# Window attention behind a group norm: parts of x one half strip further ahead, and image statistics taken by quarters

## The chip, the cores and the metric

One core of a Trainium2 chip runs the kernel. The metric is the time of one execution in device microseconds, the median of several runs; lower is better. The engines are TensorE (PE in the profile, its weight loads PEld), VectorE (DVE), ScalarE (ACT), GpSimd (POOL) and SyncE (SP), which here only issues DMAs. Each has its own queue of instructions, worked off in order; they meet through semaphores.

## The reference

x has 8 images of 128 channels and 224 x 224 pixels, in float32. Each image is normalised in 32 groups of 4 channels, the normalised image goes through an attention in windows of 7 x 7 pixels, and the result is added to x:

```python
def _gn(v, G=32, eps=1e-5):
    g = v.reshape(B_, G, C_ // G, H_, W_)
    m = jnp.mean(g, axis=(2, 3, 4), keepdims=True)
    s = jnp.var(g, axis=(2, 3, 4), keepdims=True)
    return ((g - m) / jnp.sqrt(s + eps)).reshape(v.shape)
...
Q, K, V = (conv1x1(xn, w) for w in (wq, wk, wv))     # 128 -> 64 channels
attn = softmax(einsum('nqc,nkc->nqk', Qw, Kw) * 64 ** -0.5)   # windows of 49 tokens
ow = einsum('nqk,nkc->nqc', attn, Vw)
y = conv1x1(ow, wo)                                  # 64 -> 128 channels, scaled and shifted per channel
x = x + y
```

So the mean and the variance of a whole image are needed before any of its pixels can be normalised.

## The kernel before, in words

An image is 32 strips of 7 rows; 8 strips make a group (`STRIPS`), 4 groups an image (`TG`). Half a strip, 16 windows, is an octet; a group is 16 octets, and the whole run 512. A step works on several octets at once, each in another stage. Constants named LEAD say how many octets ahead of the step's number k a stage works:

- ACT normalises octet k + 11 (`XN_LEAD`, L581) from the strip `xs` into `xn`.
- POOL rounds xn of octet k + 10 to float16 (`xh`, L278) and computes the rest `xl` = xn - xh of octet k + 9 (`SPLIT_LEAD`, L272). In each step it does xl, then xh, then `pnorm`, the probabilities of octet k + 7 times the reciprocal of their sums (L285).
- TensorE projects octet k + 8 to queries and keys (L670, `qk_ps`), as three products of the float16 parts, then to values (L670, `v_ps`); then come the scores of octet k + 7 (L718), the attention of k + 5 (L736), the output of k + 4 (L750), and the transposes of the probabilities of k + 6 (L678).
- ACT copies queries and keys (L590), values (L609) and the attended block (L616), normalises, takes exponents (L594) and copies the transposed probabilities (L601), in this order.
- DVE takes the maximum of the scores of octet k + 7 (L390), subtracts it (L397), adds up the exponents (L403), takes the reciprocal `rinv` (L409), and adds x to the two halves of the output of octet k + 4 (L420).

The order on every engine is written out by hand in `step`; `body` writes out the 16 steps of a group, and loops (`Fori`) run over groups and images. The buffers `xn`, `xh` and `xl` hold 4 octets each (`RING`). An octet is normalised only when the values of the octet 4 before it are done, which frees its place in all three.

The statistics of the next image are taken while this one is worked on: DVE reads each strip of the image after this a second time, through a ring of 4 buffers `st`, one pair of `bn_stats` (L358) per step between the maximum and the subtraction, and behind the subtraction. Each `bn_stats` leaves a record of 6 numbers; `stats` holds the 32 x 4 records of an image, each in a place of its own. In the first step of an image's last group, behind the maximum, `group_statistics` (from L361) aggregates all 128 records at once (`bn_aggr`, L369, into `moments`), then averages over the 4 channels of each norm group by transposes and reductions (`group_mean`, L340), adds the spread of the channels' means to the variance, and takes a reciprocal root by three Newton steps. The links of this chain wait for one another, and `step` lays one link in each of its seven places (`next(between, None)`). The chain ends in `scale_shift` (L379), which writes `gn_next`, scale and shift of the next image; ACT uses them from step 5 on, for the octets that run ahead into the next image. A second, short chain in step 13 (`LATE`) copies them to `gn`.

At the start, DVE takes the first image's statistics before anything else can run: the first group's strips from `xs` between the preparation of the weights, the other three groups' through the ring (a loop, L522), then the whole chain without anything between.

SP loads the strips `xs` and `st` and stores the output, in an order written out by hand: for each strip a store, a load of x, a load for the statistics.

Of the kernel before, what the change touches and what calls it, by code (L numbers as in the profile page):

```python
# [8 lines left out]
ALU = mybir.AluOpType  # L9
# [3 lines left out]
P = 128  # L13
# [32 lines left out]
PROJECT_LEAD = 8  # L46
SPLIT_LEAD = 9
XN_LEAD = 11
TRAIL = PROJECT_LEAD - ATTEND_LEAD
# [9 lines left out]
def build(nc, x, wq, wk, wv, wo, gamma, beta, mean, var, ident, out):  # L59
# [14 lines left out]
    with ExitStack() as ctx:  # L74
# [27 lines left out]
        rinv = [sb(f"rinv{j}", [P, PAIRS]) for j in range(2)]  # L102
        stats = sb("stats", [P, NS, CHUNKS, 6])
        gn = sb("gn", [P, 2])
# [72 lines left out]
        y_done = sem("y_done")  # L177
        y_added = sem("y_added")
        dve_step = sem("dve_step")

# [132 lines left out]
        def _(dve):  # L313
# [26 lines left out]
            def group_mean(dst, src, base):  # L340

                yield from chain(nc.vector.transpose(blocks[:, :], src[:, :]), base)
                yield from chain(nc.vector.tensor_reduce(bsum[:, :],
                                                         blocks[:, :].rearrange("p (a b) -> p a b", b=GN_GROUP),
                                                         AX.X, ALU.add), base)
                yield from chain(nc.vector.tensor_scalar(bmean[:, :].rearrange("p (a b) -> p a b", b=GN_GROUP),
                                                         bsum[:, :].unsqueeze(2).to_broadcast(
                                                             [P, BLK // GN_GROUP, GN_GROUP]),
                                                         1.0 / GN_GROUP, None, ALU.mult), base)
                yield from chain(nc.vector.transpose(dst[:, :], bmean[:, :]), base)  # L350

            def take_stats(g, j, strip, chunks):

                for c in chunks:
                    slot = j % STAT_RING
                    if c == 0:
                        dve.wait_ge(st_loaded[slot], 16 * (2 * (g - 1) + j // STAT_RING + 1))
                    ins = nc.vector.bn_stats(stats[:, strip, c, :], st[slot][:, c * QCOL:(c + 1) * QCOL])  # L358
                    if c == CHUNKS - 1:
                        ins.then_inc(st_used[slot], 1)  # L360

            def group_statistics(b, base):


                for j in range(STAT_RING):
                    dve.wait_ge(st_used[j], 2 * (TG * (b + 1) - 1))
                nc.vector.memset(spread[:, :], 0.0)

                link(nc.vector.bn_aggr(moments[:, 0:2], stats[:, :, :, :].rearrange("p s c v -> p (s c v)")), base)  # L369
                yield from group_mean(gmoments, moments, base)  # L370
                yield from chain(nc.vector.tensor_tensor(newton[:, :], moments[:, 0:1], gmoments[:, 0:1],
                                                         ALU.subtract), base)
                yield from chain(nc.vector.tensor_tensor(spread[:, 0:1], newton[:, :], newton[:, :], ALU.mult), base)
                yield from group_mean(gspread, spread, base)
# [47 lines left out]

            def step(g, k, last=False, stat=None, between=iter(())):
                if there(k + SCORE_LEAD, last):
                    maximum(g, k + SCORE_LEAD)
                    next(between, None)
                if stat is not None:
                    take_stats(*stat[:3], stat[3])
                    next(between, None)
# [3 lines left out]
                if stat is not None:  # L433
                    take_stats(*stat[:3], stat[4])
                    next(between, None)
# [11 lines left out]

            def body(g, strip, last=False, between=None, late=None):

# [4 lines left out]
                for k in range(OCTETS):  # L454
                    if chains.get(k) is not None:
                        between = chains[k]
                    j, c = k // 2, 2 * (k % 2)
                    step(g, k, last, None if strip is None else (g + TG + 1, j, strip + j, [c], [c + 1]), between)

# [61 lines left out]

            with dve.Fori(1, TG) as g:  # L522
                for j in range(STRIPS):
                    take_stats(g, j, g * STRIPS + j, range(CHUNKS))
            links = -steps[0]
# [6 lines left out]
            for j in range(FILL_STRIPS):  # L532
                take_stats(TG, j, j, range(CHUNKS))
            for k in range(-XN_LEAD, 0):
                j = k + XN_LEAD + FILL_STRIPS
                step(0, k, stat=(TG, j, j, [0, 1], [2, 3]) if j < STRIPS else None)
            prologue = steps[0]

            per_image = links + 2

            def last_group(b, strip):

# [14 lines left out]

                body(TG * b + TG - 1, strip, between=early(), late=late())

            with dve.Fori(0, B - 2) as b:  # L560
                with dve.Fori(0, TG - 1) as t:
                    body(TG * b + t, (t + 1) * STRIPS)
                last_group(b, 0)
            with dve.Fori(0, TG - 1) as t:
                body(TG * (B - 2) + t, (t + 1) * STRIPS)
            last_group(B - 2, None)
            with dve.Fori(NG - TG, NG - 1) as g:
                body(g, None)
            body(NG - 1, None, last=True)

# [250 lines left out]
```

## Time and profile before

| | us |
|---|---|
| median of 3 runs | 2494.2 |
| lowest and highest | 2492.2 and 2497.4 |
| the profiled execution | 2496.7 |
| its span, first to last instruction | 2494.9 |
| TensorE busy (PE) | 2333.3 (94%) |
| DVE busy | 1976.6 (79%) |
| ACT busy | 1942.9 (78%) |
| POOL busy | 1662.3 (67%) |

The profile is of one execution. Busy time is the time in which an engine works on at least one instruction; matmuls are pipelined and their ends are modelled, so a busy TensorE can still be late. A wait is told by what released it; "issue" is time in which the engine waited for nothing that the profile shows. Times in a timeline count from the span's start. The mean granted clock of TensorE was 0.992 of full speed.

### The profile page before, as it was taken

To read this page: it belongs to the slowest core of one execution; us is meant where nothing else is said; L and a number is where in the kernel's file an instruction comes from. 1 tells how busy PE (TensorE), PEld (TensorE's weight loads), DVE (VectorE), ACT (ScalarE), POOL (GpSimd) and SP (SyncE) were. 2 spreads that over 40 slices of the span, in tenths; PEclk is the share of its full clock that TensorE was granted. 3 is DMA by queue.
4 is the path that set the end of the run, shared out by engine and by line. 5 is a ranking of instruction groups with operands and counts; after the bars stand their busy time and mean duration, and the time that the engine had idled before them with its cause. 6 is when DMAs were issued, how large, how long until landed. Compare 5 with 4: busy or idle time off the path is not lost.

```text
span 2494.9 us, 139413 instructions
## 1 busy us (share of the span) xinstructions
PE 2333.3 (94%) x57351; PEld 1763.6 (71%) x57351; DVE 1976.6 (79%) x4342; ACT 1942.9 (78%) x3077; POOL 1662.3 (67%) x1546
## 2 busy tenths in 40 slices
PE   0499999999999999999999999999999999999998
PEld 0377767777677776777767777777767777777776
DVE  8878887888878888788887888878887788766666
ACT  0488877888778887888878887788877888788886
POOL 1367766776666776777766776667766777677775
PEclk9999999999999999999999999999999999999999
DMA  9667767666667776677766676667767677444452
GB/s 341 246 236 266 270 233 270 246 264 262 242 258 265 260 264 242 255 265 270 267 236 260 260 265 258 246 257 270 266 236 266 244 263 270 159 176 180 180 179 104
DMA packets 110780, 611.25 MB, mean 245 GB/s; under 512 B 13089, under 2 KB 13409, under 8 KB 110689
## 3 DMA queue, kind: packets, MB, share of 16 engines
q1 hardware_dynamic: 110688, 610.42, 65.5%
q14 instruction: 82, 0.66, 0.1%
q8 instruction: 10, 0.16, 0.0%
HBM read 404.85 MB, written 205.52 MB: 245 GB/s over the span
## 4 chain that ended last, share of the span: by engine, by line
PE 69%; issue 15%; POOL 10%; DVE 3%; ACT 2%; POOLq 0%; SPq 0%; DVEq 0%; ACTq 0%; DMA 0%
PE qk_ps L670 18%; PE y_ps L750 13%; PE v_ps L670 13%; PE pt_ps L678 9%; PE qk_ps L736 8%; PE sc_ps L718 8%; POOL xl L272 7%; POOL xh L278 3%; DVE moments L369 1%; ACT xn L581 1%; ACT prob L594 1%; DVE stats L467 0%; DVE os L420 0%; POOL pnorm L285 0%; ACT qk L590 0%
## 5 line engine op out<-in xcount | busy, mean ns | idle before, releaser
L285 POOL TENSOR_TENSOR pnorm<-prob,rinv 128x392 f32<-128x392 f32 x512 | 433.4, 846 | 740.2 <-DVE rinv L409 740.2
L272 POOL TENSOR_TENSOR xl<-xn,xh 128x784 f16<-128x784 f32 x512 | 835.5, 1632 | 2.1 <-ACT xn L581 1.9
L420 DVE SCALAR_TENSOR_TENSOR os<-y_ps,bias,xs 128x392 f32<-128x392 f32 x1024 | 628.8, 614 | 23.6 <-PE y_ps L750 23.1
L390 DVE TENSOR_REDUCE smax<-sc_ps 128x8 f32<-128x392 f32 x512 | 289.4, 565 | 386.6 <-PE sc_ps L718 373.0
L358 DVE BATCH_NORM_STATS2 stats<-st 128x392 f32 (+1 forms) x992 | 544.1, 558 | 4.6 <-DMA st<-x_dram 4.4
L590 ACT ACTIVATE qk<-qk_ps 128x784 f32<-128x784 f32 x512 | 422.3, 825 | 150.0 <-PE qk_ps L670 135.2
L581 ACT ACTIVATE xn<-xs,gn 128x784 f32<-128x784 f32 x435 | 477.2, 1097 | 64.0 <-issue 64.0
L750 PE MATMUL y_ps<-ot,woT 64*128 64x224 f32 (+1 forms) x4096 | 509.7, 366 | 0.9 <-DVE os L420 0.9
L278 POOL CAST xh<-xn 128x784 f16<-128x784 f32 x512 | 439.5, 858 | 79.8 <-ACT xn L581 79.8
L670 PEld LDWEIGHTS v_ps<-w_hi,xh 128*128 128x128 f16 x4096 | 357.9, 98 | 165.9 <-issue 165.9
L616 ACT ACTIVATE ot<-qk_ps 128x392 f32<-128x392 f32 x512 | 257.1, 502 | 274.1 <-PE qk_ps L736 274.1
L670 PE MATMUL qk_ps<-xh,w_hi 128*64 128x392 f16 x2048 | 359.8, 347 | 102.5 <-POOL xl L272 94.6
L670 PE MATMUL v_ps<-w_hi,xh 128*128 128x64 f16 x4096 | 419.1, 195 | 0.0
L670 PE MATMUL v_ps<-w_lo,xh 128*128 128x64 f16 x4096 | 414.1, 193 | 0.0
L670 PE MATMUL v_ps<-w_hi,xl 128*128 128x64 f16 x4096 | 414.0, 193 | 0.0
L750 PEld LDWEIGHTS y_ps<-ot,woT 64*128 64x128 f32 x4096 | 353.6, 186 | 42.7 <-issue 1.1
L736 PE MATMUL qk_ps<-pt,vt 49*64 49x49 f32 x16384 | 345.8, 221 | 22.4 <-ACT qk L590 20.3
L670 PEld LDWEIGHTS v_ps<-w_lo,xh 128*128 128x128 f16 x4096 | 365.1, 98 | 0.0
L670 PEld LDWEIGHTS v_ps<-w_hi,xl 128*128 128x128 f16 x4096 | 364.8, 98 | 0.0
L403 DVE TENSOR_REDUCE ssum<-prob 128x8 f32<-128x392 f32 x512 | 287.0, 560 | 89.4 <-ACT prob L594 63.5
L670 PE MATMUL qk_ps<-xl,w_hi 128*64 128x392 f16 x2048 | 347.5, 335 | 0.0
L670 PE MATMUL qk_ps<-xh,w_lo 128*64 128x392 f16 x2048 | 347.3, 334 | 0.0
(78 smaller groups left out, 3180.6 us busy)
## 6 DMA issues: line engine op xcount, KB each, us to landing
xs<-x_dram SPq DMA_DIRECT2D x256, 784.0 KB, 5.4
out_dram<-os SPq DMA_DIRECT2D x256, 784.0 KB, 3.7
st<-x_dram SPq DMA_DIRECT2D x248, 784.0 KB, 6.7
id_sb<-ident_dram SPq DMA_DIRECT2D x1, 64.0 KB, 4.0
wo_sb<-wo_dram SPq DMA_DIRECT2D x2, 32.0 KB, 3.5
wq_sb<-wq_dram SPq DMA_DIRECT2D x1, 32.0 KB, 5.5
wk_sb<-wk_dram SPq DMA_DIRECT2D x1, 32.0 KB, 5.0
wv_sb<-wv_dram SPq DMA_DIRECT2D x1, 32.0 KB, 4.6
```

The lines of the kernel that those rows point to most:

```text
L272: nc.gpsimd.tensor_tensor(xl[j][:, w, 0:TOK], xn[j][:, w, :], xh[j][:, w, 0:TOK], ALU.subtract).then_inc(xl_ready, 1)
L278: nc.gpsimd.tensor_copy(xh[j][:, w, 0:TOK], xn[j][:, w, :]).then_inc(xh_ready, 1)
L285: nc.gpsimd.tensor_tensor(pnorm[n % 2][:, :, 0:TOK], prob[n % 2][:, :, :], rinv[n % 2][:, :].unsqueeze(2).to_broadcast([P, PAIRS, TOK]), A ...
L358: ins = nc.vector.bn_stats(stats[:, strip, c, :], st[slot][:, c * QCOL:(c + 1) * QCOL])
L390: nc.vector.tensor_reduce(smax[:, :], scores(), AX.X, ALU.max).then_inc(mqk_done, 1)
L403: nc.vector.tensor_reduce(ssum[:, :], prob[n % 2][:, :, :], AX.X, ALU.add).then_inc(sum_done, 1)
L420: nc.vector.scalar_tensor_tensor(po, y_ps[h][:, 0:QCOL].rearrange("p (i c) -> p i c", i=WIN), bias[:, :], px, ALU.add, ALU.add).then_inc(y ...
L581: nc.scalar.activation(xn[j % XN_RING][:, OW * h:OW * (h + 1), :].rearrange("p w (i j) -> p w i j", j=WIN), xs[j % STRIPS][:, :].rearrange ...
L590: nc.scalar.activation(qk[n % 2][:, :, :], qk_ps[:, :, 0:QCOL], ACT.Copy).then_inc(qk_copied, 1)
L670: last = nc.tensor.matmul(out, stat[s], move[m], start=i == 0, stop=i == 2)
L736: last = nc.tensor.matmul(qk_ps[PAD * h:PAD * (h + 1), a, d * TOK:(d + 1) * TOK], vt[n % RING][rows, HALF * h + d, :], pt[n % 2][rows, HAL ...
L750: last = nc.tensor.matmul(y_ps[h][:, i * QW * WIN:e * QW * WIN].rearrange("p (i w j) -> p i w j", w=QW, j=WIN), woT[rows, :], ot[n % 2][ro ...
```

## The change

Two leads grow by one: ACT normalises octet k + 12 in step k, and POOL computes xl of octet k + 10 and xh of octet k + 11. The fill at the start has a step more. Nothing else moves on these engines.

The statistics of an image are no longer kept as 128 records. `stats` holds the 32 records of one group. In step 0 of each group, behind the maximum, `take_part` aggregates the 32 records that the group before has left (128 x 192 values in place of 128 x 768), waits for the result and copies the two numbers, mean and variance, to a place in `parts`. Ahead of that step DVE waits for the ring's counts (`strips_have_stats`). In the last group of an image the chain begins by adding up the four parts; the spread is summed over the four parts of each channel; the factor in `group_mean` is divided by 4. The chain has 25 links and is laid between the steps by `by_twos`: two links in each place. At the start, the first part is aggregated before the ring's strips, and the loop over the other three groups is written out, each followed by its part.

```diff
@@ -44,8 +44,8 @@
 SCORE_LEAD = 7
 VALUE_LEAD = 8
 PROJECT_LEAD = 8
-SPLIT_LEAD = 9
-XN_LEAD = 11
+SPLIT_LEAD = 10
+XN_LEAD = 12
 TRAIL = PROJECT_LEAD - ATTEND_LEAD
 
 RSQRT_MAGIC = 0x5F3759DF
@@ -100,7 +100,10 @@
         smax = sb("smax", [P, PAIRS])
         ssum = sb("ssum", [P, PAIRS])
         rinv = [sb(f"rinv{j}", [P, PAIRS]) for j in range(2)]
-        stats = sb("stats", [P, NS, CHUNKS, 6])
+        stats = sb("stats", [P, STRIPS, CHUNKS, 6])
+        part_moments = sb("part_moments", [P, 2])
+        parts = sb("parts", [P, TG, 2])
+        part_off = sb("part_off", [P, TG])
         gn = sb("gn", [P, 2])
         gn_next = sb("gn_next", [P, 2])
         moments = sb("moments", [P, BLK])
@@ -176,6 +179,8 @@
         o_copied = sem("o_copied")
         y_done = sem("y_done")
         y_added = sem("y_added")
+        part_done = sem("part_done")
+        part_kept = sem("part_kept")
         dve_step = sem("dve_step")
 
         block = ctx.enter_context(nc.Block())
@@ -346,31 +351,42 @@
                 yield from chain(nc.vector.tensor_scalar(bmean[:, :].rearrange("p (a b) -> p a b", b=GN_GROUP),
                                                          bsum[:, :].unsqueeze(2).to_broadcast(
                                                              [P, BLK // GN_GROUP, GN_GROUP]),
-                                                         1.0 / GN_GROUP, None, ALU.mult), base)
+                                                         1.0 / (GN_GROUP * TG), None, ALU.mult), base)
                 yield from chain(nc.vector.transpose(dst[:, :], bmean[:, :]), base)
 
-            def take_stats(g, j, strip, chunks):
+            def take_stats(g, j, chunks):
 
                 for c in chunks:
                     slot = j % STAT_RING
                     if c == 0:
                         dve.wait_ge(st_loaded[slot], 16 * (2 * (g - 1) + j // STAT_RING + 1))
-                    ins = nc.vector.bn_stats(stats[:, strip, c, :], st[slot][:, c * QCOL:(c + 1) * QCOL])
+                    ins = nc.vector.bn_stats(stats[:, j, c, :], st[slot][:, c * QCOL:(c + 1) * QCOL])
                     if c == CHUNKS - 1:
                         ins.then_inc(st_used[slot], 1)
 
+            def strips_have_stats(g):
+                for j in range(STAT_RING):
+                    dve.wait_ge(st_used[j], 2 * g)
+
+            def take_part(n, part):
+
+                nc.vector.bn_aggr(part_moments[:, :],
+                                  stats[:, :, :, :].rearrange("p s c v -> p (s c v)")).then_inc(part_done, 1)
+                dve.wait_ge(part_done, n + 1)
+                nc.vector.tensor_copy(parts[:, part, :], part_moments[:, :]).then_inc(part_kept, 1)
+
             def group_statistics(b, base):
 
-
-                for j in range(STAT_RING):
-                    dve.wait_ge(st_used[j], 2 * (TG * (b + 1) - 1))
                 nc.vector.memset(spread[:, :], 0.0)
-
-                link(nc.vector.bn_aggr(moments[:, 0:2], stats[:, :, :, :].rearrange("p s c v -> p (s c v)")), base)
+                dve.wait_ge(part_kept, TG * (b + 1))
+                yield from chain(nc.vector.tensor_reduce(moments[:, 0:2], parts[:, :, :].rearrange("p t v -> p v t"),
+                                                         AX.X, ALU.add), base)
                 yield from group_mean(gmoments, moments, base)
-                yield from chain(nc.vector.tensor_tensor(newton[:, :], moments[:, 0:1], gmoments[:, 0:1],
+                yield from chain(nc.vector.tensor_scalar(part_off[:, :], parts[:, :, 0], gmoments[:, 0:1], None,
                                                          ALU.subtract), base)
-                yield from chain(nc.vector.tensor_tensor(spread[:, 0:1], newton[:, :], newton[:, :], ALU.mult), base)
+                yield from chain(nc.vector.tensor_tensor(part_off[:, :], part_off[:, :], part_off[:, :], ALU.mult),
+                                 base)
+                yield from chain(nc.vector.tensor_reduce(spread[:, 0:1], part_off[:, :], AX.X, ALU.add), base)
                 yield from group_mean(gspread, spread, base)
                 yield from chain(nc.vector.scalar_tensor_tensor(gvar[:, :], gmoments[:, 1:2], GN_EPS, gspread[:, 0:1],
                                                                 ALU.add, ALU.add), base)
@@ -420,18 +436,20 @@
                 nc.vector.scalar_tensor_tensor(po, y_ps[h][:, 0:QCOL].rearrange("p (i c) -> p i c", i=WIN),
                                                bias[:, :], px, ALU.add, ALU.add).then_inc(y_added, 1)
 
-            def step(g, k, last=False, stat=None, between=iter(())):
+            def step(g, k, last=False, stat=None, between=iter(()), part=None):
                 if there(k + SCORE_LEAD, last):
                     maximum(g, k + SCORE_LEAD)
+                    if part is not None:
+                        take_part(*part)
                     next(between, None)
                 if stat is not None:
-                    take_stats(*stat[:3], stat[3])
+                    take_stats(*stat[:2], stat[2])
                     next(between, None)
                 if there(k + SCORE_LEAD, last):
                     below_maximum(g, k + SCORE_LEAD)
                     next(between, None)
                 if stat is not None:
-                    take_stats(*stat[:3], stat[4])
+                    take_stats(*stat[:2], stat[3])
                     next(between, None)
                 if there(k + OUTPUT_LEAD, last):
                     residual(g, k + OUTPUT_LEAD, 0)
@@ -445,7 +463,7 @@
                 if there(k + SCORE_LEAD, last):
                     inverse(g, k + SCORE_LEAD)
 
-            def body(g, strip, last=False, between=None, late=None):
+            def body(g, part, more=True, last=False, between=None, late=None):
 
 
 
@@ -455,7 +473,10 @@
                     if chains.get(k) is not None:
                         between = chains[k]
                     j, c = k // 2, 2 * (k % 2)
-                    step(g, k, last, None if strip is None else (g + TG + 1, j, strip + j, [c], [c + 1]), between)
+                    if k == 0 and part is not None:
+                        strips_have_stats(g + TG)
+                    step(g, k, last, (g + TG + 1, j, [c], [c + 1]) if more else None, between,
+                         (g + TG, part) if k == 0 and part is not None else None)
 
             link(nc.vector.memset(moments[:, :], 0.0))
             link(nc.vector.memset(powers[:, :], 1.0))
@@ -519,9 +540,12 @@
             dve.wait_ge(w_split, 3)
             nc.vector.memset(sc_ps[:, :, :], 0.0).then_inc(sc_cleared, 1)
 
-            with dve.Fori(1, TG) as g:
+            take_part(0, 0)
+            for g in range(1, TG):
                 for j in range(STRIPS):
-                    take_stats(g, j, g * STRIPS + j, range(CHUNKS))
+                    take_stats(g, j, range(CHUNKS))
+                strips_have_stats(g)
+                take_part(g, g)
             links = -steps[0]
             for _ in group_statistics(0, 0):
                 pass
@@ -530,15 +554,20 @@
                 pass
 
             for j in range(FILL_STRIPS):
-                take_stats(TG, j, j, range(CHUNKS))
+                take_stats(TG, j, range(CHUNKS))
             for k in range(-XN_LEAD, 0):
                 j = k + XN_LEAD + FILL_STRIPS
-                step(0, k, stat=(TG, j, j, [0, 1], [2, 3]) if j < STRIPS else None)
+                step(0, k, stat=(TG, j, [0, 1], [2, 3]) if j < STRIPS else None)
             prologue = steps[0]
 
             per_image = links + 2
 
-            def last_group(b, strip):
+            def by_twos(links):
+                for n, _ in enumerate(links):
+                    if n % 2:
+                        yield
+
+            def last_group(b, more):
 
 
                 steps[0] = prologue
@@ -555,18 +584,18 @@
                     dve.wait_ge(xn_ready, OCTETS * TG * (b + 1))
                     yield from scale_shift(gn, gn_ready, base)
 
-                body(TG * b + TG - 1, strip, between=early(), late=late())
+                body(TG * b + TG - 1, TG - 1, more, between=by_twos(early()), late=late())
 
             with dve.Fori(0, B - 2) as b:
                 with dve.Fori(0, TG - 1) as t:
-                    body(TG * b + t, (t + 1) * STRIPS)
-                last_group(b, 0)
+                    body(TG * b + t, t)
+                last_group(b, True)
             with dve.Fori(0, TG - 1) as t:
-                body(TG * (B - 2) + t, (t + 1) * STRIPS)
-            last_group(B - 2, None)
+                body(TG * (B - 2) + t, t)
+            last_group(B - 2, False)
             with dve.Fori(NG - TG, NG - 1) as g:
-                body(g, None)
-            body(NG - 1, None, last=True)
+                body(g, None, False)
+            body(NG - 1, None, False, last=True)
 
 
         @block.scalar
```

## Rows read from the trace of the kernel before

**Rows 1.** The page: the chain that ended last, shares of the span by line.
```profile
PE qk_ps L670 18%; PE y_ps L750 13%; PE v_ps L670 13%; PE pt_ps L678 9%; PE qk_ps L736 8%; PE sc_ps L718 8%; POOL xl L272 7%; POOL xh L278 3%; DVE moments L369 1%; ACT xn L581 1%; ACT prob L594 1%; DVE stats L467 0%; DVE os L420 0%; POOL pnorm L285 0%; ACT qk L590 0%
```
**Rows 2.** Windows: stretch, length, busy of PE, PEld, DVE, ACT, POOL; clock; DMA.
```profile
540.60:613.50 72.90, 72.22 (x1796) 54.72 (x1795) 59.42 (x129) 60.68 (x97) 51.68 (x48) 1.00 0.70 264
613.50:692.20 78.70, 72.78 (x1795) 54.93 (x1794) 66.25 (x154) 60.48 (x96) 51.71 (x48) 1.00 0.66 245
692.20:768.00 75.80, 73.77 (x1794) 55.36 (x1795) 59.40 (x131) 60.66 (x96) 51.70 (x48) 0.98 0.68 255
```
**Rows 3.** Timeline of ACT, first and last copy: start, us, instruction [idle before].
```profile
93.44 0.83 ACT L590 ACTIVATE qk<-qk_ps 128x784 f32<-128x784 f32 x1 [3.12 <-PE qk_ps L670]
...
2476.65 0.82 ACT L590 ACTIVATE qk<-qk_ps 128x784 f32<-128x784 f32 x1 [0.65 <-PE qk_ps L670]
```
**Rows 4.** Waits, 540.6 to 613.5: who <- releaser: us, times, longest.
```profile
PEld qk_ps L670 <- issue: 2.2, 8, 0.4
PEld qk_ps L670 <- POOL xl L272: 1.8, 8, 0.3
```
**Rows 5.** Timeline of the weight loads, two projections and the transposes between.
```profile
575.76 0.11 PEld L670 LDWEIGHTS qk_ps<-xh,w_hi 128*64 128x64 f16 x2 [0.41 <-issue]
...
579.73 0.42 PEld L678 LDWEIGHTS pt_ps<-id_sb,pnorm 128*128 128x128 f32 x4 [0.20 <-issue]
580.32 0.11 PEld L670 LDWEIGHTS qk_ps<-xh,w_hi 128*64 128x64 f16 x2 [0.17 <-issue]
```
**Rows 6.** Timeline of POOL, the same stretch.
```profile
573.91 1.63 POOL L272 TENSOR_TENSOR xl<-xn,xh 128x784 f16<-128x784 f32 x1
...
578.36 1.64 POOL L272 TENSOR_TENSOR xl<-xn,xh 128x784 f16<-128x784 f32 x1
579.93 0.86 POOL L278 CAST xh<-xn 128x784 f16<-128x784 f32 x1
```
**Rows 7.** Timeline of DVE, the same stretch.
```profile
574.64 0.55 DVE L397 TENSOR_TENSOR prob<-sc_ps,smax 128x392 f32<-128x392 f32 x1
...
578.36 0.57 DVE L390 TENSOR_REDUCE smax<-sc_ps 128x8 f32<-128x392 f32 x1 [0.89 <-PE sc_ps L718]
```
**Rows 8.** Timeline of ACT, the same stretch.
```profile
575.62 0.62 ACT L594 ACTIVATE prob<-prob,undo 128x392 f32<-128x392 f32 x1
...
577.09 0.83 ACT L590 ACTIVATE qk<-qk_ps 128x784 f32<-128x784 f32 x1 [0.47 <-PE qk_ps L670]
```
**Rows 9.** Timeline of DVE in an image's last group.
```profile
651.82 3.58 DVE L369 BATCH_NORM_AGGREGATE moments<-stats 128x2 f32<-128x768 f32 x1
...
656.05 0.17 DVE L343 TENSOR_REDUCE bsum<-blocks 128x8 f32<-128x32 f32 x1
656.14 0.56 DVE L397 TENSOR_TENSOR prob<-sc_ps,smax 128x392 f32<-128x392 f32 x1
...
664.95 1.44 DVE L338 TENSOR_TENSOR root<-root,newton 128x1 f32<-128x1 f32 x1
...
667.97 0.14 DVE L338 TENSOR_TENSOR root<-root,newton 128x1 f32<-128x1 f32 x1
...
670.42 0.14 DVE L381 COPY gn_next<-root 128x1 f32<-128x1 f32 x1
```
**Rows 10.** Timeline of DVE at the start.
```profile
82.01 0.21 DVE L342 STREAM_TRANSPOSE blocks<-moments 128x32 f32<-128x32 f32 x1
82.26 0.19 DVE L343 TENSOR_REDUCE bsum<-blocks 128x8 f32<-128x32 f32 x1
...
87.04 11.32 DVE L358 BATCH_NORM_STATS2 stats<-st 128x6 f32<-128x392 f32 x24
```
**Rows 11.** Timeline of POOL in the same last group as rows 9.
```profile
664.74 1.63 POOL L272 TENSOR_TENSOR xl<-xn,xh 128x784 f16<-128x784 f32 x1
...
670.14 0.84 POOL L285 TENSOR_TENSOR pnorm<-prob,rinv 128x392 f32<-128x392 f32 x1 [2.97 <-DVE rinv L409]
```
**Rows 12.** Timeline of DVE, first maximum behind an image change.
```profile
1331.24 0.57 DVE L390 TENSOR_REDUCE smax<-sc_ps 128x8 f32<-128x392 f32 x1 [2.79 <-issue]
```

## The prediction, made before the changed kernel was run

> **What bounds the kernel now.** The chain of waits comes first: most of what ends last is TensorE's own work, but POOL's two lines that split x (xl 7%, xh 3%) stand in it, though POOL is busy for 67% only [rows 1]. So TensorE is the engine to fill, and something in the path over POOL makes it late.
>
> The table of windows, cut at the groups of 16 half strips (octets, one step each), shows where. A regular group takes 72.9 us; the one in which the next image's statistics are finished takes 78.7, 5.8 more; the one behind it 75.8, 2.9 more, at a granted clock of 0.98 [rows 2]. The copy of the first octet's queries and keys starts at 93.44 and that of the last at 2476.65: 2383.2 us for 511 steps [rows 3]. 511 x 72.9/16 = 2328, so the seven image changes cost 55 us together; 93 us of start and 18 us of end remain.
>
> Then the waits inside a regular group. Before its 16 projections the weight load sits idle 2.2 + 1.8 = 4.0 us [rows 4]. The least idle time before a projection is 0.17 (580.32); 575.76 has 0.41 [rows 5]. 16 x 0.17 = 2.7, so 1.3 us in each group are real waiting. What for: xl of 573.91 ends at 575.54, and the projection follows 0.22 later; that POOL instruction began behind the norm, which waits for DVE's reciprocal [rows 5, 6]. The path is scores, maximum, exponent, sum, reciprocal, norm, xl, projection, and it spans two steps; TensorE could be faster.
>
> **The change part by part.**
>
> *Leads 10 and 12.* Nothing is added: the same instructions run on POOL and ACT, one octet further on. The projection of an octet needed xl of POOL's step just before its own; now it needs that of two steps before, 4.5 us earlier, so the wait ends early in every regular step. Covered are all steps but the first 8, 5 at each of seven changes and 2 behind each: 512 - 57 = 455, or 28.4 groups; 28.4 x 1.28 = 36 us. What is late next: the transposes, whose norm had ended when xl began at 578.36, for a load at 579.73, 1.3 us later [rows 5, 6]; DVE, idle 0.89 before a maximum [rows 7]; ACT, idle 0.47 before its copy [rows 8]. All these exceed the 0.08 that a step gains. Lower bound: only what the view of waits itself lays on xl, 1.8 - 8 x 0.17 = 0.44 a group, 12.5 us. Upper bound: 38. I take 36, as the excess follows xl's end at a fixed distance. The normalising ACT instruction asks for a values block that the copy before it has already waited for, and the strip of x is asked for 7 steps (32 us) after its load is issued instead of 8, against 5.4 us to landing on the page; SP issues nothing more, in the same order.
>
> *Parts of the statistics.* Each of the 28 groups of images 0 to 6 gets in its first step, behind the maximum, one aggregation of 32 records in place of 128, a wait for it and a copy; 21 of them stand in regular groups. The whole aggregation took 3.58 [rows 9]. A quarter of it is 0.90; with the copy behind its wait (a waiting link follows the one before by 0.25, 82.01 to 82.26 [rows 10]) and less overlap at its ends I take 1.05, as a price by element is nearest to the rows; the ends are 0.5 (one record's own price, 11.32/24 [rows 10]) and 3.8 (a price that doesn't fall with size). Queued behind it on DVE: the subtraction, for which the exponents on ACT wait, and behind these the next copy of queries and keys, for which TensorE's attend block waits. ACT's room is 0.43 between the subtraction's end (575.19) and the exponents (575.62) and 0.47 before that copy, of which a step without the wait of 575.76 keeps some 0.23 [rows 7, 8]; so 1.05 - 0.66 = 0.4 us gets through: 21 x 0.4 = +8.4 us (0 to 65). The reciprocal is 1.05 late, and the transposes have about 1.0 to spare, so they add nothing.
>
> *A port.* DVE's small product at 664.95 lasts 1.44 and ends as POOL's xl of 664.74 does (666.37), where its sister at 667.97 takes 0.14; yet the copy at 670.42 takes 0.14 inside POOL's norm of 670.14 [rows 9, 11]. So a product of two tensors waits for POOL, and a copy of one element doesn't. The Trainium skill (SBUF — State Buffer, section on the two separate sides) says that a DVE instruction with two SBUF inputs, or in a two-port mode, which an fp32 copy within SBUF brings on, is blocked for the whole of a running GpSimd instruction. The trace agrees for two inputs, and not for that copy; by the rule the parts' copies, of two elements, would block as well (rival E), and the sum would be 21 us higher.
>
> *The chain, two links at a time.* In the last group of an image the large aggregation goes (3.58 at once, ahead of the step's subtraction); instead stand the part (1.05) and 25 links, where there were 23, laid in pairs into 13 places: 7 in step 0, 6 in step 1, so the chain ends in step 1 and not in step 3. A link set alone between other work costs 0.09 (656.05 to 656.14 [rows 9]); a pair costs one waiting link more, 0.25 + 0.09, some 0.33. Step 0 thus loses 1.05 + 7 x 0.33 = 3.4 and step 1 2.0, and I add 1.0 for one product that meets xl, as that of 664.95 does. Of 6.4, two steps of DVE's idle time (0.65 each, the 0.89 of [rows 7] less what shorter steps take) and the transposes' 1.0 are taken off: 4.1. The window shows 5.8 now; the gain is 7 x 1.7 = 12 us. Ends: a stall of 1.5 (30 us gained) and of 6.8 (7 lost).
>
> *The group behind an image change.* DVE sits idle 2.79 before its first maximum, by "issue" [rows 12], as its outer loop starts over; that stays. Seven changes at 5.8 make 41 of the 55 us; the groups behind make 14, of which the part that a late xl adds goes: 2 gained (0 to 6).
>
> *The start.* The large aggregation there goes (-3.6), four parts of 1.05 and 0.5 for links come; the stats' waits for their loads cover part of the first three: 0 (-2 to +3). ACT normalises four octets before the first copy, not three, and 28 records instead of 24 stand ahead of the first maximum: these 24 took 11.32 [rows 10], so 1.9 late, half of it hidden as xl no longer follows the first norm: +1 (-1 to +3).
>
> Sum: -36 + 8.4 - 12 - 2 + 0 + 1 = -40.6. The profiled execution took 2496.7 (span 2494.9 and 1.8 around it): 2456.1. It stands 2.5 above the median of the three runs, 2494.2, so 2453.6 as a median, 2454.
>
> **Rivals.**
> (A) *Only a part of the waiting was xl's.* For it: where POOL is not named, half of the idle time before projections is called "issue" [rows 4]. Against: 575.76 is one of these, and it follows xl's end by 0.22. Then 12.5 in place of 36: 2477.
> (B) *Another wait takes xl's place in the regular steps.* Attend waits for ACT's copy in the same step, which starts when the projection ends, idle 0.47 or not [rows 8]. Against: the step from 575.76 to 580.32 takes 4.56 and ends without waiting, so it would be short already. Then 0 in place of 36: 2490, no change.
> (C) *Slower: an aggregation's price doesn't fall with its length.* Place: step 0 of each group. At 3.6 a part, 3.75 - 0.65 = 3.1 us get through 21 times (+65), the seven changes take a us more (+7), the start 3 x 3.6 (+11): -36 + 65 + 7 - 2 + 11 + 1 = +46, 2540. All these terms against the 36 and 2: it decides from about 2.2 us a part. Against: 3.58 for 768 inputs, beside 11.32 for 24 instructions of 392 [rows 9, 10], is time by element, not a fixed price.
> (D) *More is swallowed.* With xl a step ahead only the transposes tie DVE to TensorE; if the parts are hidden wholly and a change stalls for 1.5: -36 - 30 - 6 + 1 = -71, 2423.
> (E) *The part's copy waits for POOL.* In a regular first step it would be ready at about 579.8 and wait for the cast's end at 580.79 [rows 6], 1.0 more behind the same 0.66 of room: 21 x 1.0, 2475. For it: the product of 664.95. Against: the copy of 670.42.
>
> **How the numbers follow.** The forecast (2454, its own range 2441 to 2467) 0.50; A 0.18; D 0.12; E 0.08; B 0.06; C 0.06. 0.2% is 5 us, about what a measurement here can tell from no change. A, D, E and the forecast are faster: 0.88; B within: 0.06; C slower: 0.06. The range takes in D below, and A and E above with a few us on top for a costlier start: 2422 to 2482.
>
> **What would show it.** Leads: a regular step of about 4.47, idle time before projections near 0.17 x 16 in a group, xl ending over 4 us before its projection. Parts: a row of some 0.9 us in each group and a first step some 0.4 longer; a longer copy row that ends with POOL's would show the port. Chain: gn_next written in step 1, the last group some 4 us longer than a regular one. Wrong would be a regular group that still takes 72.9, or aggregations above 2.2 us.

## The result, and the profile after

The changed kernel takes 2459.7 us (median of 4 runs, 2457.6 to 2461.6), the kernel before 2493.2: ratio 0.9865, 95% interval 0.9847 to 0.9883. The forecast was 2454, its range 2422 to 2482.

The page of the changed kernel, its span, busy times and chain (the lines that answer to [rows 1]):

```profile
span 2459.8 us, 138862 instructions
...
PE 2323.0 (94%) x57351; PEld 1763.5 (72%) x57351; DVE 1993.7 (81%) x4414; ACT 1941.4 (79%) x3077; POOL 1662.9 (68%) x1546
...
PE 86%; issue 6%; DVE 4%; ACT 2%; POOL 1%; DVEq 0%; SPq 0%; DMA 0%; ACTq 0%; POOLq 0%
PE qk_ps L699 22%; PE y_ps L779 18%; PE v_ps L699 16%; PE pt_ps L707 11%; PE qk_ps L765 10%; PE sc_ps L747 10%; DVE part_moments L373 1%; ACT qk L619 1%; DVE prob L413 0%; ACT pt L630 0%; DVE root L343 0%; DVE stats L488 0%; POOL pnorm L290 0%; POOL xl L277 0%; DVE stats L363 0%
```

Of POOL's xl and xh, 10% of the chain in [rows 1], xh is gone from it and xl rounds to 0%; TensorE's own share rose from 69 to 86%. What is new in it is DVE's `part_moments`.

Windows of the changed kernel, columns as in [rows 2]: the first group, a regular group, the last group of an image, the group behind it, and a group of the last image, which takes no statistics:

```profile
93.40:169.50 76.10, 68.54 (x1629) 51.74 (x1629) 55.92 (x120) 57.44 (x91) 51.05 (x48) 0.93 0.58 210
537.10:609.20 72.10, 71.74 (x1796) 54.69 (x1795) 60.31 (x132) 60.50 (x97) 51.70 (x48) 1.00 0.71 267
609.20:685.60 76.40, 74.51 (x1796) 55.88 (x1795) 65.18 (x158) 60.55 (x96) 51.69 (x48) 0.98 0.67 252
685.60:760.30 74.70, 73.10 (x1795) 55.22 (x1795) 60.51 (x134) 60.70 (x96) 51.73 (x48) 0.98 0.69 259
2230.90:2302.40 71.50, 71.50 (x1797) 54.55 (x1795) 47.42 (x98) 60.49 (x97) 51.70 (x48) 1.00 0.49 180
```

A regular group fell from 72.9 to 72.1, and to 71.5 where there is no part to take; the last group fell from 78.7 to 76.4. The first group is the one that grew (0.93 granted clock).

The waits of the weight load in that regular group (us in total, times, longest), against [rows 4]:

```profile
PEld qk_ps L699 <- issue: 1.3, 8, 0.2
PEld qk_ps L699 <- POOL xl L277: 1.3, 8, 0.2
PEld qk_ps L765 <- issue: 0.5, 1, 0.5
```

The 4.0 us before the projections are now 2.6, about 16 x 0.17, the least idle time seen there. One new line stands below: 0.5 us, once in a group, before the attend block. The timeline of the changed kernel around a first step, engines mixed, shows both:

```profile
569.97 1.65 POOL L277 TENSOR_TENSOR xl<-xn,xh 128x784 f16<-128x784 f32 x1
...
574.21 0.57 DVE L406 TENSOR_REDUCE smax<-sc_ps 128x8 f32<-128x392 f32 x1 [0.65 <-PE sc_ps L747]
...
574.44 1.63 POOL L277 TENSOR_TENSOR xl<-xn,xh 128x784 f16<-128x784 f32 x1
...
574.70 1.01 DVE L373 BATCH_NORM_AGGREGATE part_moments<-stats 128x2 f32<-128x192 f32 x1
...
575.86 0.24 DVE L376 COPY parts<-part_moments 128x2 f32 x1
...
576.14 0.11 PEld L699 LDWEIGHTS qk_ps<-xh,w_hi 128*64 128x64 f16 x2 [0.17 <-POOL xl L277]
...
577.06 0.62 ACT L623 ACTIVATE prob<-prob,undo 128x392 f32<-128x392 f32 x1 [0.72 <-DVE prob L413]
...
577.96 0.81 ACT L619 ACTIVATE qk<-qk_ps 128x784 f32<-128x784 f32 x1
```

The projection at 576.14 needs the xl that ended at 571.62, 4.5 us earlier; before, it was 0.22 [rows 5, 6]. The part takes from 574.70 to 576.00, where the next statistics begin; ACT sits idle 0.72 before the exponents behind it, and ACT's copy starts at 577.96 without any idle time before it ([rows 8]: 0.47): that is the 0.5 us.

The table gives the length of a group in us, from ACT's first copy of queries and keys in it to the first in the next, as means over all groups of a kind, one profiled execution of each kernel. There are 14 regular groups, 7 last ones and 7 behind an image change; the seventh last group takes no records, and the seventh behind a change has neither records nor a part. "No statistics" are the two groups after that; the very last group of the run is not in the table.

| kernel | first group | regular | last of an image | behind it | no statistics | time, median |
|---|---|---|---|---|---|---|
| before | 73.1 | 72.87 | 78.88 | 74.87 | 72.89 | 2493 to 2495 |
| changed | 76.1 | 72.09 | 76.04 | 74.26 | 71.52 | 2459.7 |
| leads only | 75.0 | 71.57 | 76.42 | 73.74 | 71.56 | 2452.4 |
| statistics only | 74.6 | 74.41 | 77.90 | 75.39 | 72.76 | 2516.3 |
| part and copy ahead | 75.0 | 72.57 | 76.40 | 74.35 | 71.52 | 2468.7 |
| one strip ahead of the fill | 71.9 | 72.09 | 76.02 | 74.30 | 71.51 | 2457.8 |
| single links | 74.7 | 72.09 | 73.38 | 74.38 | 71.56 | 2442.0 |
| part ahead, copy late | 74.4 | 71.57 | 76.07 | 73.67 | 71.57 | 2449.7 |
| leads, one strip | 73.0 | 71.54 | 77.17 | 73.24 | 71.53 | 2449.7 |
| all three | 72.2 | 71.57 | 73.41 | 73.87 | 71.56 | 2429.8 |

Before to changed: 14 x 0.78 + 7 x 2.84 + 7 x 0.61 - 3.0 + 2 x 1.37 = 34.8 of the 35.1 us by which the span fell; the rest lies in the run's last group and the end.

### The profile page after: what moved, and what is told of

Same layout as the page of the kernel before. It is cut to its first block, busy times and chain, and to the rows that moved or that the text cites. A ratio compares the mean times of both kernels' runs of the same rounds, so it can differ in the third digit from the quotient of the medians.

```text
span 2459.8 us, 138862 instructions
## 1 busy us (share of the span) xinstructions
PE 2323.0 (94%) x57351; PEld 1763.5 (72%) x57351; DVE 1993.7 (81%) x4414; ACT 1941.4 (79%) x3077; POOL 1662.9 (68%) x1546
## 4 chain that ended last, share of the span: by engine, by line
PE 86%; issue 6%; DVE 4%; ACT 2%; POOL 1%; DVEq 0%; SPq 0%; DMA 0%; ACTq 0%; POOLq 0%
PE qk_ps L699 22%; PE y_ps L779 18%; PE v_ps L699 16%; PE pt_ps L707 11%; PE qk_ps L765 10%; PE sc_ps L747 10%; DVE part_moments L373 1%; ACT qk L619 1%; DVE prob L413 0%; ACT pt L630 0%; DVE root L343 0%; DVE stats L488 0%; POOL pnorm L290 0%; POOL xl L277 0%; DVE stats L363 0%
## 5 line engine op out<-in xcount | busy, mean ns | idle before, releaser
L363 DVE BATCH_NORM_STATS2 stats<-st 128x6 f32<-128x392 f32 x992 | 543.6, 558 | 4.8 <-DMA st<-x_dram 4.8
L610 ACT ACTIVATE xn<-xs,gn 128x784 f32<-128x784 f32 x428 | 469.2, 1097 | 63.9 <-issue 63.9
L779 PE MATMUL y_ps<-ot,woT 64*128 64x224 f32 (+1 forms) x4096 | 515.4, 365 | 2.2 <-DVE os L436 2.2
L765 PE MATMUL qk_ps<-pt,vt 49*64 49x49 f32 x16384 | 344.6, 221 | 30.4 <-ACT qk L619 28.4
L623 ACT ACTIVATE prob<-prob,undo 128x392 f32<-128x392 f32 x512 | 313.7, 613 | 53.6 <-DVE prob L413 53.5
```

Source lines behind the costliest of these rows:

```text
L363: ins = nc.vector.bn_stats(stats[:, j, c, :], st[slot][:, c * QCOL:(c + 1) * QCOL])
L610: nc.scalar.activation(xn[j % XN_RING][:, OW * h:OW * (h + 1), :].rearrange("p w (i j) -> p w i j", j=WIN), xs[j % STRIPS][:, :].rearrange ...
L623: nc.scalar.activation(prob[n % 2][:, :, :], prob[n % 2][:, :, :], ACT.Exp, scale=undo[:, 0:1]).then_inc(exp_done, 1)
L765: last = nc.tensor.matmul(qk_ps[PAD * h:PAD * (h + 1), a, d * TOK:(d + 1) * TOK], vt[n % RING][rows, HALF * h + d, :], pt[n % 2][rows, HAL ...
L779: last = nc.tensor.matmul(y_ps[h][:, i * QW * WIN:e * QW * WIN].rearrange("p (i w j) -> p i w j", w=QW, j=WIN), woT[rows, :], ot[n % 2][ro ...
```

## The experiments

**The leads by themselves.**

```diff
-SPLIT_LEAD = 9
-XN_LEAD = 11
+SPLIT_LEAD = 10
+XN_LEAD = 12
```

> The two leads alone on the kernel before. Theory (a regular step waited for xl and nothing else; the parts cost 0.55 in each group's first step): a regular group takes 71.5 as the groups 28 to 30 of the changed kernel, which have no parts; the last group of an image still holds the 3.58 aggregation, but with the transposes' 1.0 of room it costs some 5.2 above 71.5; the start costs 3 to 4 more than before. Time about 2447, faster than the changed kernel by 12. Rival (the statistics carry a good part of the gain): the last groups stay at 5.8 above a regular one and the group behind at 2.9, and the time is 2465 to 2480.

Measured: 2452.4 us (2449.5 to 2453.7; ratio 0.983, 0.9813 to 0.9846), 7 us below the changed kernel. That is 5 above the 2447 expected. Windows: a regular group, a last one, another last one, and a group behind an image change:

```profile
534.40:606.00 71.60, 71.60 (x1797) 54.62 (x1798) 59.45 (x130) 60.71 (x97) 51.69 (x48) 1.00 0.72 269
606.00:683.40 77.40, 74.51 (x1794) 56.28 (x1793) 65.35 (x154) 60.61 (x96) 51.70 (x48) 0.96 0.66 249
900.00:975.80 75.80, 72.74 (x1796) 55.12 (x1797) 66.05 (x155) 60.61 (x96) 51.72 (x48) 1.00 0.68 254
683.40:756.90 73.50, 71.73 (x1797) 54.65 (x1797) 59.50 (x132) 60.61 (x97) 51.67 (x48) 1.00 0.70 263
```

In the regular group TensorE counts as busy for all of it. The regular groups are 71.57, as expected, and the last groups 76.42 on the mean, 4.85 above a regular one where it was 6.0: the whole aggregation already costs less once xl is a step ahead. So the leads carry more than the whole gain, and the statistics take some 7 us of it away again. The mean of 76.42 mixes granted clocks: of the six last groups with records, the two at 1.00 took 75.8, two at 0.98 took 76.7 and two at 0.96 took 77.4 to 77.5. The changed kernel's six took 76.4 to 76.5, three of them at 1.00:

```profile
904.50:981.00 76.50, 73.38 (x1795) 55.37 (x1796) 65.22 (x157) 60.56 (x96) 51.70 (x48) 1.00 0.67 252
981.00:1055.40 74.40, 71.80 (x1794) 54.65 (x1795) 60.39 (x133) 60.47 (x96) 51.73 (x48) 1.00 0.69 260
```

The second line is its group behind a change: 74.4, where the leads alone give 73.5.

**The statistics by themselves.** The changed kernel with the leads at 9 and 11.

> The parts and the chain by twos alone, leads as before. Theory: xl hangs on the reciprocal, so the 1.25 of a part go through to TensorE almost whole (a group with a part about 1.0 longer than 72.9, 21 times), the last groups gain 1 each: about 2505, slower than before. Rival (the statistics are worth their predicted 12 by themselves and the parts hide): 2485 to 2492.

Measured: 2516.3 us (2514.6 to 2516.8; ratio 1.0085, 1.0068 to 1.0102), slower than before, and 11 above what the theory gave. The waits of the weight load in a regular group:

```profile
PEld qk_ps L699 <- issue: 2.3, 9, 0.4
PEld qk_ps L699 <- POOL xl L277: 2.1, 7, 0.8
PEld qk_ps L765 <- issue: 1.0, 1, 1.0
```

A part now costs twice: 1.0 at the attend block in its own step, and a further 0.5 at the next projection, whose xl comes late behind the norm. A group takes 74.41, 1.54 longer than before, and not 1.0. In this kernel the part's copy met POOL's cast in every regular group, and took 0.78 to 0.84 there.

**Where the part stands.** The part ahead of the first maximum, in DVE's idle time, with a memset that takes the ring's waits:

```diff
+                if part is not None:
+                    take_part(*part)
                 if there(k + SCORE_LEAD, last):
                     maximum(g, k + SCORE_LEAD)
-                    if part is not None:
-                        take_part(*part)
```

> The changed kernel with the part ahead of the first step's maximum, in DVE's idle time there (a small memset of 0.1 takes the waits). Theory by the port: the copy of two elements waits for POOL's running xl, as in the changed kernel, where it ends 0.02 behind xl's end; ahead of the maximum it comes when xl has just begun and waits some 1.4, so the maximum is 1.9 late, a group with a part is 0.5 to 0.8 longer than in the changed kernel: about 2472. Rival (the copy meets POOL by chance and waits for nothing): the part fills the 0.65 idle, a group falls to 71.6: about 2449.

Measured: 2468.7 us (2468.3 to 2469.6), 9 slower than the changed kernel; a regular group takes 72.57. Timeline of POOL and DVE in a first step:

```profile
574.80 1.63 POOL L278 TENSOR_TENSOR xl<-xn,xh 128x784 f16<-128x784 f32 x1
...
575.26 1.20 DVE L377 COPY parts<-part_moments 128x2 f32 x1
576.37 0.55 DVE L407 TENSOR_REDUCE smax<-sc_ps 128x8 f32<-128x392 f32 x1
```

The copy of two numbers lasts 1.20 and ends at 576.46, 0.03 behind xl (576.43); over the run it lasts up to 1.57, and 0.17 behind most image changes, where POOL rests. Then the other half of the test: the aggregation stays ahead of the maximum and the copy goes to a place where POOL rests (in the last group of an image everything as in the changed kernel):

```diff
+                if split:
+                    nc.vector.memset(mark[:, :], 0.0)
+                    aggregate_part()
                 if there(k + SCORE_LEAD, last):
                     maximum(g, k + SCORE_LEAD)
...
                     residual(g, k + OUTPUT_LEAD, 1)
+                    if split:
+                        keep_part(part[1])
```

> The changed kernel with the part's aggregation ahead of the maximum (a memset of 0.06 takes the waits) and its copy behind the second residual, where POOL rests; in the last group of an image as it was. Theory of the port: the copy now waits for nothing (0.17), the maximum is 0.5 late, less than ACT's 0.66 of room: a regular group with a part falls from 72.1 to 71.5 to 71.7, time 2448 to 2451. Rival (it was the aggregation's length and not where the copy meets POOL): 72.1 or more, as in the run with both ahead, 2460 to 2469.

Measured: 2449.7 us (2448.1 to 2451.1), 10 below the changed kernel. Timeline and window of a regular group:

```profile
570.69 1.02 DVE L378 BATCH_NORM_AGGREGATE part_moments<-stats 128x2 f32<-128x192 f32 x1
...
571.40 1.63 POOL L278 TENSOR_TENSOR xl<-xn,xh 128x784 f16<-128x784 f32 x1
...
571.63 0.50 DVE L412 TENSOR_REDUCE smax<-sc_ps 128x8 f32<-128x392 f32 x1
...
574.98 0.16 DVE L382 COPY parts<-part_moments 128x2 f32 x1
...
534.00:605.60 71.60, 71.60 (x1796) 54.65 (x1797) 60.25 (x133) 60.61 (x97) 51.65 (x48) 1.00 0.71 269
```

The same aggregation of 1.02 hides wholly: 71.57 with it, 71.57 without (leads only). The copy takes 0.16. So a group's 0.52 came from the place of the part, behind the maximum and beside xl, and not from its work. With the aggregation ahead in both kernels, the copy's place alone is worth 1.0 a group (72.57 and 71.57).

**The links.** One link in each place instead of two, in six of the seven changes:

```diff
-                body(TG * b + TG - 1, TG - 1, more, between=by_twos(early()), late=late())
+                body(TG * b + TG - 1, TG - 1, more, between=early() if more else by_twos(early()), late=late())
```

> The changed kernel with the chain laid one link in each place, as before the change (in the last of the seven image changes, whose steps have fewer places, still two). Theory: a pair costs a waiting link, some 0.33, a single one 0.09, so the chain's cost falls from 4.3 to 2.2 and spreads over four steps, each with 0.65 of DVE's idle time: the last group of an image falls from 76.4 to 72.8 to 73.5 in six of seven changes, time 2439 to 2444. Rival (the same work on DVE costs the same wherever it lies, or the late link makes ACT wait for gn_next): 76, 2458 to 2462.

Measured: 2442.0 us (2440.6 to 2442.1; ratio 0.9789, 0.9773 to 0.9805), 18 below the changed kernel; the last groups take 73.38. Timeline of DVE in a last group, a link between two other instructions; its window:

```profile
643.24 0.57 DVE L363 BATCH_NORM_STATS2 stats<-st 128x6 f32<-128x392 f32 x1
643.73 0.19 DVE L347 STREAM_TRANSPOSE blocks<-moments 128x32 f32<-128x32 f32 x1
643.84 0.52 DVE L413 TENSOR_TENSOR prob<-sc_ps,smax 128x392 f32<-128x392 f32 x1
...
604.10:677.40 73.30, 72.31 (x1795) 54.99 (x1795) 63.75 (x158) 60.62 (x96) 51.68 (x48) 1.00 0.70 263
```

The link holds up the next instruction by 0.11. In the changed kernel's last group a pair, and further on one of the products:

```profile
649.00 0.17 DVE L348 TENSOR_REDUCE bsum<-blocks 128x8 f32<-128x32 f32 x1
649.20 0.18 DVE L351 TENSOR_SCALAR bmean<-bsum 128x32 f32<-128x32 f32 x1
649.30 0.57 DVE L413 TENSOR_TENSOR prob<-sc_ps,smax 128x392 f32<-128x392 f32 x1
...
654.68 1.63 POOL L277 TENSOR_TENSOR xl<-xn,xh 128x784 f16<-128x784 f32 x1
...
654.95 1.37 DVE L343 TENSOR_TENSOR root<-root,newton 128x1 f32<-128x1 f32 x1
```

The pair holds it up by 0.30. All of the pairs fall into two steps, the single links spread over four. POOL is not the difference: with single links two of them meet xl in this group (648.96, 0.62 long, and 652.98, 1.07 long), with pairs only the product of 654.95. DVE's idle time is part of it: in the seventh change, where DVE takes no records, the changed kernel's pairs make a last group of 73.6, 2.0 above a group without a part instead of 4.9. How much of the 3.1 us a group is the waiting inside a pair, and how much the crowding of two steps, was not separated.

**The start.** One strip's statistics ahead of the fill in place of two (24 records ahead of the first maximum), first in the changed kernel, then with the leads alone:

```diff
-FILL_STRIPS = 2
+FILL_STRIPS = 1
```

> The changed kernel with one strip's statistics ahead of the fill in place of two (24 records ahead of the first maximum, as before the change). Theory: the first group's loss at the start comes from the 1.9 by which the first maximum is late and from the half clock that follows: the first group falls from 76.1 to 73 to 74.5, time 2457. Rival (the longer fill costs by itself): the first group stays at 76.

> The two leads alone with one strip's statistics ahead of the fill. Theory: the first group falls from 75.0 to 72, the rest as with the leads alone: 2449. Rival (the first group's loss was chance of the clock): 2452.

Measured: 2457.8 us (2456.6 to 2459.9) and 2449.7 (2448.5 to 2453.1). The first group's window in the first of the two:

```profile
93.20:165.10 71.90, 68.77 (x1630) 51.48 (x1629) 55.74 (x120) 57.62 (x91) 51.04 (x48) 0.98 0.61 222
```

Timelines of DVE up to the first maximum, in the changed kernel and in the first of the two:

```profile
99.07 1.97 DVE L363 BATCH_NORM_STATS2 stats<-st 128x6 f32<-128x392 f32 x4 [0.76 <-DMA st<-x_dram]
100.95 0.55 DVE L406 TENSOR_REDUCE smax<-sc_ps 128x8 f32<-128x392 f32 x1
...
98.14 0.57 DVE L406 TENSOR_REDUCE smax<-sc_ps 128x8 f32<-128x392 f32 x1
```

The first group falls by 4.2 and by 2.0. The times agree with 2 to 3 us less, but their ranges overlap with those of the kernels compared, so in the time alone this stays within the noise. The groups themselves do not overlap: five kernels with the two strips and the longer fill took 74.4 to 76.1, the three with one strip 71.9 to 73.0. With two strips the last four records come late by their own 1.97 and by a wait for their load (0.76), so the first maximum stands at 100.95; with one strip it stands at 98.14, as before the change (98.27). With the leads alone it moves as far, from 101.01 to 98.02, at a granted clock of 0.95 in both, so the 2.0 there are not the clock's; in the changed kernel, where the clock rises from 0.93 to 0.98 as well, its share of the 4.2 was not separated.

**All three.** Single links, the aggregation ahead with a late copy, one strip ahead of the fill.

> The changed kernel with single links in six changes, the aggregation ahead with a late copy, and one strip ahead of the fill. If each of these acts as the theory has it and they add up: -18, -10, -3 from 2459.7, about 2428. If they overlap (the parts' gain lies in the same steps as the links'): 2435 to 2440.

Measured: 2429.8 us (2428.7 to 2433.1; ratio 0.9746, 0.973 to 0.9763), 30 below the changed kernel: the gains add up. The chain of its page:

```profile
PE 89%; issue 6%; DVE 3%; POOL 1%; ACT 1%; SPq 0%; DVEq 0%; DMA 0%; ACTq 0%; POOLq 0%
```

Against the leads with one strip (2449.7) the statistics by parts are now worth 20 us. The idea was good; its places were not.

## Why the prediction was right or wrong

- *The leads: as forecast in the regular groups.* 36 us over 28.4 groups is 1.27 a group; the leads alone give 1.30. What was argued from the fixed distance of 0.22 behind xl's end, that the "issue" half of the idle time belonged to xl as well, holds; rivals A and B fall. In all the leads alone give 43 us (2495.2 to 2452.4 in the same series), as the last groups gain by them too.
- *The parts: right path, too small.* Forecast 0.4 a group, measured 0.52 in the regular ones (72.09 - 71.57). The path was the one named: subtraction, exponents, copy, attend. The part is 1.30 long in place of 1.05: the aggregation takes 1.01, not 0.90, and the copy waits for xl. 0.66 of room then leaves 0.64; 0.5 got through.
- *The port: misjudged.* From the copy of one element at 670.42 [rows 9, 11] I gave rival E 0.08. The copy of two elements does wait: wherever it began well inside an xl it ended 0.01 to 0.03 behind it, in the changed kernel's groups 0.24 to 0.36 long, 0.17 where POOL rested. The Trainium skill (SBUF — State Buffer, the two separate sides) says this of an fp32 copy within SBUF; the runs agree for two elements. The copies of one element did not wait, even for xl. In the changed kernel one takes 0.14 with over a microsecond of xl to come:

```profile
709.59 1.63 POOL L277 TENSOR_TENSOR xl<-xn,xh 128x784 f16<-128x784 f32 x1
...
709.85 0.14 DVE L397 COPY gn<-root 128x1 f32<-128x1 f32 x1
```

So the step from one element to two was the mistake. E's price of 1.0 was wrong too: here the copy slips in behind xl and does not wait for the cast as well, so it cost some 0.1.

- *The chain: the size hit, the reason missed.* Forecast 12 us; a last group's excess over a group without a part fell from 6.0 to 4.5, 10.8 us. But the leads alone, with the old chain, bring it to 4.85, so in the means the chain's share is under 3. At equal granted clock it is a loss in the six changes with records: at 1.00 the old chain's last groups take 75.8 and the new one's 76.4 to 76.5. It gains in the seventh (75.2 to 73.6), and where the old chain's groups ran at a lower clock; whether the long aggregation brings that clock on is not shown. The step that failed is the one that took the room of 1.0 at the transposes and the idle time off the new chain's 6.4 only: the old chain had that room as well once xl ran ahead. By the same prices the old chain held up DVE for 3.58 + 23 x 0.09 + 1.0 = 6.7; I never set the two side by side, and they are nearly equal. That 10.8 stands so near to 12 is luck.
- *Behind an image change: missed.* Forecast 2 gained, and 0.4 for the part as elsewhere. These groups differ by up to 1.5 with the granted clock, so compare those at 1.00: 74.4 to 74.6 before, 73.4 to 73.5 with the leads alone, 74.4 to 74.6 in the changed kernel. The leads give 1.1, less than in a regular group, so nothing was gained beyond them. With the statistics all of that is lost again: they cost 1.1 here, where 0.4 was forecast for the part. DVE's gap before its first maximum, 2.6 to 2.9 long in five changes before and with the leads alone, is 2.9 to 3.1 in the changed kernel; how much of the 1.1 comes from that, and how much from the part behind the maximum, was not separated.
- *The start: mis-sized.* Forecast +1 (up to +3). The first copy stands where it stood (93.39 after 93.44), as forecast, but the first group is 3.0 longer, where the leads in 8 of its steps and a part make it 0.2 shorter: +3.2. The forecast let the first maximum come 1.9 late and hid half of that; it came 2.7 late, 1.97 for the four records and 0.76 of waiting for their load, and the granted clock of the group fell from 0.98 to 0.93.
- *Slower (C):* the price falls with length, 1.01 for 192 values beside 3.58 for 768. *More swallowed (D)* did not come either: neither did the parts hide wholly, nor did a change stall for 1.5 only.

So the time came out 6 us above the forecast. Spread over the groups, with the steps that it left out at each change taken as 5 in the last group and 2 behind it, the forecast expected a gain of 12.3 in the regular groups (measured 10.9), 18.2 in the last ones (19.9), 7.4 behind the changes (4.3), a loss of 0.8 in the first (3.0), and 3.8 in the rest (3.0). The total is as near as it is partly because the leads gave in the last groups what the chain was to give.

## What to carry to other kernels

An engine that is busy for two thirds can still set the pace, if the busiest one waits for its last instruction in each round: give that product one round more of lead before looking at anything else, and price every other edit again with the room that this opens, on both sides of the comparison. Work laid between the steps of a full engine costs by its place: the same 1.0 us aggregation was free in idle time and cost 0.5 behind the maximum, and one link in a place cost 0.1 where a waiting pair cost 0.3. When two edits come together, measure each alone; here one was worth 43 us and the other took some 7 of them back.

## What the runs showed of the hardware

An aggregation of records took 1.011 us for 192 values and 3.585 for 768. A line through these two sizes, an estimate, gives about 4.5 ns a value and 0.15 us besides: (3.585 - 1.011)/576 and 1.011 - 192 x 0.00447. A DVE copy of two floats a partition from SBUF to SBUF took 0.16 to 1.57 us, by what POOL was doing at the time: begun well inside xl or the cast it ended 0.01 to 0.03 behind them. A copy of one float took 0.14 inside a running xl.
